# A decoder block's gated expert output: bias and residual computed ahead, one operation per tile from PSUM, two stores per group

## What was changed

The sum becomes gs * Y + (gs * b2sum + xs). The inner bracket is computed in place in xs, one tile in each of the steps 28 to 31, after that step's `hidden_lo`. The outer part is one operation per tile that reads PSUM. `down` of step 31 signals y_half after its first two tiles, and each half of yo is finished, signalled and stored by itself. SyncE's loop over the groups is unrolled.

```diff
-            with sp.Fori(0, GROUPS) as g:
-                sp.wait_ge(fin, g + 1)
-                sp.dma_start(out[g], yo).then_inc(out_dma, 16)
-            sp.wait_ge(out_dma, GROUPS * 16)
+            for g in range(GROUPS):
+                for j in range(2):
+                    sp.wait_ge(fin, 2 * g + j + 1)
+                    sp.dma_start(out[g][:, 2 * j:2 * j + 2, :], yo[:, 2 * j:2 * j + 2, :]).then_inc(out_dma, 16)
+            sp.wait_ge(out_dma, GROUPS * 32)
...
+                    if m == MCH - 1 and t == 1:
+                        mm.then_inc(y_half, 1)
                 mm.then_inc(f2_ps, 1)
...
+            def gate_bias(g, t):
+                if t == 0:
+                    dve.wait_ge(ng_done, g + 1)
+                    if isinstance(g, int) and g == 0:
+                        dve.wait_ge(b2_sum, 1)
+                last = dve.scalar_tensor_tensor(tokens(g, t), b2sum[:, :], gs[:, 7, t:t + 1], tokens(g, t),
+                                                ALU.mult, ALU.add)
+                if t == TILES - 1:
+                    last.then_inc(x_gated, 1)
...
             def finish(g):
-                dve.wait_ge(f2_ps, nth(MSTEP_F2, 2, g, MCH - 1))
-                if isinstance(g, int) and g == 0:
-                    dve.wait_ge(b2_sum, 1)
-                if not (isinstance(g, int) and g == 0):
-                    dve.wait_ge(out_dma, g * 16)
+                dve.wait_ge(x_gated, g + 1)
                 for j in range(2):
-                    last = dve.tensor_tensor(yo[:, 2 * j:2 * j + 2, :],
-                                             Y[j][:, :].rearrange("p (t d) -> p t d", t=2),
-                                             b2sum[:, :].unsqueeze(1).to_broadcast([P, 2, D]), ALU.add)
-                last.then_inc(y_read, 1)
-                dve.wait_ge(y_read, nth(GRP_F1, 2, g, 0))
-                dve.wait_ge(ng_done, g + 1)
-                for t in range(TILES):
...
-                    last = dve.scalar_tensor_tensor(yo[:, t, :], yo[:, t, :], gs[:, 7, t:t + 1], src,
-                                                    ALU.mult, ALU.add)
-                last.then_inc(fin, 1)
+                    if j == 0:
+                        dve.wait_ge(y_half, g + 1)
+                    else:
+                        dve.wait_ge(f2_ps, nth(MSTEP_F2, 2, g, MCH - 1))
+                    if not (isinstance(g, int) and g == 0):
+                        dve.wait_ge(out_dma, g * 32)
+                    for t in (2 * j, 2 * j + 1):
+                        last = dve.scalar_tensor_tensor(yo[:, t, :], Y[j][:, (t % 2) * D:(t % 2 + 1) * D],
+                                                        gs[:, 7, t:t + 1], tokens(g, t), ALU.mult, ALU.add)
+                    last.then_inc(fin, 1)
+                dve.wait_ge(fin, 2 * g + 2)
+                dve.sem_inc(y_read, 1)
...
                         gating(g, m - 6)
+                    if m >= MCH - TILES:
+                        gate_bias(g, m - MCH + TILES)
```

More of the change, by code:

```diff
@@ L248, in build @@
         fin = sem("fin")
+        y_half = sem("y_half")
+        x_gated = sem("x_gated")
         k_zero = sem("k_zero")
@@ L1289, in gating @@
                     dve.tensor_tensor(gs[:, 7, :], gs[:, 5, :], gs[:, 3, :], ALU.mult).then_inc(ng_done, 1)
-            def finish(g):
-                dve.wait_ge(f2_ps, nth(MSTEP_F2, 2, g, MCH - 1))
-                if isinstance(g, int) and g == 0:
-                    dve.wait_ge(b2_sum, 1)
-                if not (isinstance(g, int) and g == 0):
-                    dve.wait_ge(out_dma, g * 16)
-                for j in range(2):
-                    last = dve.tensor_tensor(yo[:, 2 * j:2 * j + 2, :],
-                                             Y[j][:, :].rearrange("p (t d) -> p t d", t=2),
-                                             b2sum[:, :].unsqueeze(1).to_broadcast([P, 2, D]), ALU.add)
-                last.then_inc(y_read, 1)
-                dve.wait_ge(y_read, nth(GRP_F1, 2, g, 0))
-                dve.wait_ge(ng_done, g + 1)
-                for t in range(TILES):
-                    at = g * TILES + t
-                    src = xs[:, at, :] if isinstance(at, int) else \
-                        xs[:, bass.ds(at, 1), :].rearrange("p a d -> p (a d)")
-                    last = dve.scalar_tensor_tensor(yo[:, t, :], yo[:, t, :], gs[:, 7, t:t + 1], src,
-                                                    ALU.mult, ALU.add)
-                last.then_inc(fin, 1)
@@ new lines, in tokens @@
+            def tokens(g, t):
+                at = g * TILES + t
+                return xs[:, at, :] if isinstance(at, int) else \
+                    xs[:, bass.ds(at, 1), :].rearrange("p a d -> p (a d)")
+            def gate_bias(g, t):
[7 more added lines that the diff above has]
+                    last.then_inc(x_gated, 1)
```

## The computation

```python
x = x + attn(layernorm(x)); x = x + xattn(layernorm(x), ctx)
# expert layer, xf = layernorm(x) as N x 256
logits = xf @ gate_w.T + gate_b
logits = logits * rsqrt(mean(logits**2) + eps) * rms_w
g = max(softmax(logits / 0.5)); norm_g = g / (g + 1e-6)
h = gelu(einsum('nd,edh->neh', xf, w1) + b1)
y = einsum('neh,ehd->ned', h, w2) + b2
x = x + (y * norm_g[:, None, None]).sum(axis=1)
```

## Baseline

| | before |
|---|---|
| median of 3 runs | 907.7 us |
| profiled execution | 908.18 us, its span 906.4 us |
| PE busy | 861.6 us (95%) |
| DVE busy | 562.3 us (62%) |
| ACT busy | 626.7 us (69%) |
| mean granted TensorE clock | 0.991 of full speed |

### Profiler output for the unedited kernel

The page is one execution under the profiler, slowest core; times in us unless marked ns, Lnnn a source line. Parts: engine busy times, 40 slices in busy tenths (PEclk is TensorE's granted clock), DMA queues, the critical chain, the costliest instruction groups (busy, mean ns, idle before and its releaser), DMA issues.

```text
span 906.4 us, 18085 instructions
## 1 busy us (share of the span) xinstructions
PE 861.6 (95%) x6299; PEld 781.1 (86%) x6299; DVE 562.3 (62%) x1167; ACT 626.7 (69%) x1772; POOL 308.7 (34%) x355
## 2 busy tenths in 40 slices
PE   8899999999999987999998799999999999999997
PEld 6798989989998976888888689999999999999996
DVE  5788898888889866787887755454223322332223
ACT  4988888888887865989898956754454445444542
POOL 4564564445455658465755520000000000000000
PEclk9999999999999997999999999999999999999999
DMA  5410000000000027555455113310000000000000
GB/s 179 146 41 1 2 1 1 2 1 2 1 25 1 2 55 184 127 149 132 103 140 140 48 52 102 94 34 24 1 1 1 24 0 0 0 24 1 1 1 24
DMA packets 21792, 42.29 MB, mean 47 GB/s; under 512 B 3144, under 2 KB 3152, under 8 KB 21712
## 3 DMA queue, kind: packets, MB, share of 16 engines
q1 hardware_dynamic: 21120, 40.91, 16.5%
q10 hardware_dynamic: 592, 0.34, 0.2%
HBM read 30.75 MB, written 10.49 MB: 45 GB/s over the span
## 4 chain that ended last, share of the span: by engine, by line
PE 71%; DVE 11%; ACT 11%; issue 4%; DMA 2%; POOL 1%; SPq 0%; DVEq 0%; ACTq 0%; POOLq 0%
PE Y L562 24%; PE A L562 22%; PE S L562 14%; ACT probs L949 6%; PE T L677 3%; DVE arena L1112 2%; PE O L562 2%; DVE nm L1143 2%; DVE PT L1038 2%; PE O L694 2%; DVE arena L1038 1%; PE O L697 1%; ACT PT L957 1%; DMA stage<-arena 1%; PE S L655 1%
## 5 line engine op out<-in xcount | busy, mean ns | idle before, releaser
L1038 DVE TENSOR_TENSOR PT<-probs,PT 128x512 fp32r<-128x512 f32 x128 | 90.0, 703 | 231.0 <-ACT PT L1018 231.0
L562 PEld LDWEIGHTS Y<-arena,PT 128*128 128x128 f32 x1536 | 199.9, 191 | 11.4 <-DVE PT L1038 1.4
L562 PE MATMUL Y<-arena,PT 128*128 128x256 f32 x1536 | 204.0, 283 | 0.4
L949 ACT ACTIVATE probs<-S,nm 128x128 f32<-128x128 f32 x512 | 181.0, 371 | 30.2 <-DVE nm L1143 28.1
L1382 POOL TENSOR_TENSOR probs<-probs,rinv 128x512 f32<-128x512 f32 x128 | 133.2, 1041 | 173.6 <-DVE rinv L1148 173.5
L562 PE MATMUL A<-XT,arena 128*128 128x512 f32 x612 | 160.4, 396 | 1.4 <-DVE arena L1112 1.1
L1018 ACT ACTIVATE PT<-probs 128x512 fp32r<-128x512 f32 x128 | 80.8, 631 | 101.7 <-PE Y L562 101.3
L562 PEld LDWEIGHTS A<-XT,arena 128*128 128x128 f32 x612 | 107.9, 189 | 21.8 <-DVE arena L1112 4.3
L949 ACT ACTIVATION_READ_ACCUMULATOR probs<-S,nm 128x1 f32 x512 | 107.5, 210 | 0.0
L1038 DVE TENSOR_TENSOR PT<-T,PT 128x512 fp32r<-128x512 f32 x128 | 87.4, 683 | 23.4 <-ACT PT L957 21.5
L562 PE MATMUL S<-XT,arena 128*128 128x512 f32 x384 | 99.9, 395 | 0.0
(11 more groups left out here) (134 smaller groups left out, 1424.0 us busy)
## 6 DMA issues: line engine op xcount, KB each, us to landing
wst<-in_pieces SPq DMA_DIRECT2D x52, 256.0 KB, 2.6
stage<-arena SPq DMA_DIRECT2D x32, 256.0 KB, 2.3
arena<-stage SPq DMA_DIRECT2D x48, 128.0 KB, 3.9
arena<-stage SPq DMA_DIRECT2D x24, 256.0 KB, 3.9
xs<-in_x SPq DMA_DIRECT2D x4, 512.0 KB, 4.1
craw<-in_ctxT SPq DMA_DIRECT2D x4, 512.0 KB, 3.9
out<-craw SPq DMA_DIRECT2D x4, 512.0 KB, 2.6
rowc<-in_rows ACTq DMA_DIRECT2D x1, 264.0 KB, 5.4
```

The costliest lines, as they stand in the source:

```text
L562: mm = pe.matmul(acc, lhs[a], rhs[b], start=first and i == 0, stop=last and i == 2, skip_group_check=shared)
L949: last = act.activation(probs[:, n % 4, u * P:(u + 1) * P], S[n % 2][:, u * P:(u + 1) * P], ACT.Exp, bias=nm[:, n % 4, u:u + 1], accum_out ...
L1038: dve.tensor_tensor(out_, src, hi.bitcast(F32), ALU.subtract).then_inc(sem_, 1)
```

## A guess before measuring

TensorE was taken to set the pace in the expert stage, with only the last group's output exposed. About -2.4 us at the end and +0.6 us at three boundaries gave net -1.8 us, 905.9 us, range 904.9 to 907.3.

## Measured

Run time stayed within half a per cent, down by 0.2%.

| | before | after |
|---|---|---|
| median, 20 runs each | 908.17 us | 906.74 us |
| range | 906.21 to 909.74 | 904.09 to 908.29 |
| profiled execution, its span | 908.18, 906.4 us | 907.82, 906.0 us |
| VectorE busy | 562.3 us | 563.1 us |

The ratio of the times is 0.998, with a 95% interval of 0.9974 to 0.9987. The 20 executions of a kernel scatter over 3.5 us before and 4.2 us after, so the two single spans, 0.4 us apart, say little by themselves. What the change does is read from stretches inside the traces.

A forecast was written before the change was run, and what follows sets the result against it.

The forecast's parts named there:

- shorter end of the kernel: Last group's exposed output: less work after TensorE's end, a smaller last store and fewer loop register operations, about -2.4 us together.
- The arithmetic: Last group's end: VectorE finishes near 901.2, not 903.19, taking 2.0 us out of the path.
- The last store: End of the kernel: the last store carries 256 KB, not 512 KB, and lands in 2.3 us, not 2.6.
- The unrolled loop: Last store's issue: it loses the loop's register operations, about 0.1 us.
- The boundary: Three group boundaries: fourth precomputed tile, 0.42 to 0.48 us against 0.25 us slack before XT, loses 0.2 us each, +0.6 us.
- The gaps for the other three tiles: VectorE before group boundaries: the other three precomputed tiles fall into gaps of 1 to 2 us.
- An earlier release of Y buys nothing: Group boundary: TensorE first spends 2.91 us on A products and 1.85 us on gate logits, so earlier Y release gains nothing.
- The way to a slower time: Boundaries: extra operations before XT break TensorE's stream, 3 times 1.2 us, giving 909.0 us; chance of slower 0.03.

## Review

### Why the prediction was right, and which term was off

The forecast was 905.9 us, 1.8 us below before, by a shorter end of the kernel (-2.4 us) against a small loss at each group boundary (+0.6 us in all). Measured were 906.74 us against 908.17 us, a ratio of 0.998 (0.9974 to 0.9987), or 1.8 us less; the medians themselves lie 1.43 us apart. Both effects came. That the ratio gives the forecast's 1.8 us to the digit is luck: by the traces the end gained 2.78 us and the boundaries lost 0.56 us, 2.2 us net, which its interval of 1.2 to 2.4 us holds as well.

In what follows, the tail is the time from the start of the last group's last weight loads for `down` to the end of the span. The boundary distance is the time from the start of such loads at the end of a group to TensorE's first loads for the next group. A precomputed tile is gs * b2sum + xs for 128 tokens.

**The main cause is the end of the last group.** The tail took 7.94 us before and takes 5.16 us after: -2.78 us. After TensorE's end VectorE works 1.99 us less, the last store takes 0.63 us less, and SyncE issues it 0.14 us sooner. Over the first group's last `down` and all that follows, losses included, the traces show 286.79 us before and 284.53 us after: -2.26 us.

| kernel | tail | VectorE at work in it | last store, issue to end | boundary distance, median of three | first group's last `down` to end | ratio to before |
|---|---|---|---|---|---|---|
| before | 7.94 us | 1.74 to 4.73 us | 3.04 us | 1.42 us | 286.79 us | |
| halves alone, arithmetic of before | 6.80 us | 1.07 to 4.30 us | 2.47 us | 1.41 us | 285.64 us | 0.9986 (0.9978 to 0.9995) |
| new arithmetic alone, one store | 6.48 us | 1.80 to 3.46 us | 3.00 us | 1.60 us | 285.87 us | 0.9989 (0.9978 to 0.9999) |
| the change | 5.16 us | 1.07 to 2.72 us | 2.41 us | 1.60 us | 284.53 us | 0.998 (0.9974 to 0.9987) |
| the change, fourth precomputed tile behind XT | 5.18 us | 1.07 to 2.73 us | 2.42 us | 1.42 us | 284.03 us | 0.9966 (0.9953 to 0.9979) |

All kernels but before have SyncE's store loop unrolled, about 0.15 us of each tail's gain. Neither part of the change carries the gain by itself. Halves alone take 1.14 us off the tail, the new arithmetic alone 1.46 us, both 2.78 us. In both kernels with halves VectorE goes from the first half straight into the second, so the second half waits for VectorE and not for TensorE. The halves let VectorE begin about 0.7 us sooner. With the old arithmetic they also make its work longer, 3.23 us in place of 2.99 us, as the wait between addition and gating comes twice. The new arithmetic has no such wait, and its work is 1.65 us with halves and 1.66 us without. That is why both parts together give more than their sum.

The ratios alone don't show this, as their intervals overlap. It rests on the tails, of one trace each, and these repeat where the code is the same: 5.16 and 5.18 us in the last two rows, whose ends don't differ in the program, and three boundary distances within 0.03 us of each other in every trace.

**The arithmetic, right.** Said was that VectorE's work after TensorE's end would shrink by 2.0 us. Before, it ran from 900.20 to 903.19, with TensorE's end at 900.17. After, TensorE's end is modelled at 902.53, and the last operation ends at 903.56: 3.02 us became 1.03 us, 1.99 us less. The first half isn't quite out of the way, though: its second operation starts at 902.31 and the second half's first at 902.70, 0.39 us behind it and 0.17 us after TensorE's modelled end. One operation that takes Y from PSUM has the same length as one on SBUF had, 474 ns against 479 ns for 128x256. The Trainium skill, VectorE: DVE Perf Modes, section "The perf-mode tier table (the rule you actually need)", lists tensor_tensor in fp32 at the 1x mode from SBUF and from PSUM alike. The trace before agrees: tensor_tensor of 128x512 took 686 ns with Y from PSUM and 684 ns with all of it in SBUF.

**The last store, mis-sized.** The forecast took 0.3 us for a store of half the size: the output store of 512 KB lands after 2.6 us, and for 256 KB it took the 2.3 us of other stores of that size, those from the weights' arena. Measured from its issue to the end it is 2.41 us and not 3.04 us: -0.63 us, because the last 256 KB land in 2.0 us. With one store of 512 KB put back in the unrolled kernel it was 3.00 us, and with halves and the old arithmetic 2.47 us, so the size is the reason. This term is nearly all of the difference between the tail's 2.78 us and the forecast's 2.4 us. The step that missed was to price the last store by a median of transfers in mid-kernel. The output's own stores of 256 KB show how far such a median is off: theirs is 2.3 us too, but at the first boundary the two took 2.6 and 3.1 us to land, and at the end 2.0 us each. The Trainium skill, DMA: Bandwidth & Descriptors, section "Anatomy of one DMA — SWDGE (gpsimd) path", describes a transfer on the GpSimd path as a fixed part of about 2.0 us plus bytes over 436 GB/s. From that figure I estimate 0.6 us for the 256 KB saved. These stores go through SyncE's queue, where the difference between 2.6 us and 2.0 us agrees with that slope. The fixed part doesn't agree: 2.0 us is here the whole of a 256 KB store.

**The unrolled loop, right in size.** Said was that SyncE would issue the last store 0.1 us sooner; from VectorE's end to the issue it fell from 0.17 to 0.03 us.

**The boundary, right.** Said was that the fourth precomputed tile would delay XT by 0.42 to 0.48 us against a slack of about 0.25 us, and cost 0.2 us at each of three boundaries. Measured was a boundary distance of 1.60 us in place of 1.42 us, 0.56 us in all. XT was ready 0.39 us later, 1.53 us after the loads began and not 1.14 us: both terms were a little smaller than said, and the loss came out as forecast. With that operation alone moved behind XT, and all else left, the distance was 1.42 us again, and the ratio to before 0.9966 (0.9953 to 0.9979). TensorE is the engine that such a delay holds up: in stretches of 40 us it is busy 99.6 to 100% from 540 us on in the trace before (more than the 97 to 99% said with the profile before), and VectorE 24 to 53%.

**The gaps for the other three tiles, roughly right.** Said was that they fall into gaps of 1 to 2 us on VectorE. The gaps were 0.74 to 3.02 us, and even the shortest holds the 0.39 us by which one more operation puts off the next.

**An earlier release of Y buys nothing, right.** Said was that TensorE has its own work to do before it writes Y again. From the next group's first loads to those of its first `down` it is 5.82 us after (623.06 to 628.88) and was 5.83 us before (621.02 to 626.85). VectorE is through with Y 1.51 us after those first loads now and was at 1.61 us before. So the change hardly moved the release, and in both traces it lies over 4 us ahead of the loads that need it.

**The way to a slower time didn't come.** Said was that 1.2 us might be lost at each boundary, for a time of 909.0 us (its own terms give 907.7 - 2.4 + 3.6 = 908.9). Lost were 0.18 to 0.20 us: XT came 0.39 us later, and TensorE was held only for what exceeded the slack, an estimated 0.2 us (0.39 - 0.18).

### What to carry to other kernels

As long as the busiest engine has other work and doesn't wait for it, an epilogue that repeats per group costs time only in the last group. Price it from that group's own rows, from the last matrix product to the span's end. Shorten it by precomputing what doesn't need the product and by halving the final store. Work that is moved out of it should stand behind, not ahead of, the operation that the busiest engine waits for next. Here the same operation, two places later on VectorE, costs nothing at the boundary (1.42 us) and nothing in the tail (5.18 us against 5.16 us).

### What was not expected

The traces differ by nearly as much before the changed code as behind it. The first group's last `down` begins at 619.61 us in the profile of before and at 621.47 us in that of after, though nothing ahead of its step 28 was changed on TensorE. Much of it goes with the clock that TensorE was granted in the first 40 us. Mean over the stretch from 20 to 40 us (busy time, number, granted clock, DMA share, GB/s), before and then after:

```profile
20.00:40.00 20.00, 16.20 (x101) 0.91 0.53 185
```

```profile
20.00:40.00 20.00, 16.12 (x97) 0.83 0.54 185
```

Six products in that stretch show it, in the timeline of before and then of after:

```profile
29.34 1.86 PE L562 MATMUL A<-CT,arena 128*128 128x512 f32 x6
```

```profile
29.31 2.76 PE L565 MATMUL A<-CT,arena 128*128 128x512 f32 x6
```

They start together and last 0.9 us longer where the clock was lower; the next like group starts at 34.44 and 35.65 us. In both, TensorE had waited 3.3 us for GpSimd's probs until 27 us. From 28 to 30 us the granted clock is then 0.50 (1.2 GHz) in both, and from 30 to 32 us it is 1.00 (2.4 GHz) before and still 0.50 after. So 1.2 of the 1.86 us are there by 36 us. The traces stay 1.2 us apart until 332 us and are 1.8 us apart at 366 us; what made them drift in between stays open. The kernels with 0.91 in this stretch (before, and the one with the tile behind XT) reach the first group's last `down` at 619.61 and 619.87 us, and those with 0.83 (after, one store, halves alone) at 621.16 to 622.13 us. With one trace of each kernel this can't be told from an effect of the program itself. But the executions of one and the same kernel vary in the same way. Of the 20 of the kernel after, the nine with a mean granted clock of 0.991 took 907.6 us on average, the nine with 0.992 took 905.9 us, and the two with 0.994 took 904.5 us. The Trainium skill, TensorE: Matmul & The Clock Gate, section "What's actually happening", notes that the number of slow products at a kernel's start varies from run to run of the same kernel. The runs here agree in that the clock of one kernel varies; the products that differ in the traces come at 29 us, not at the very start. Hence a change of 2 us here is read from stretches and from repeated times, not from two spans.
